# Output projection of an attention block in 14 tiles from a ring of heads, with the low parts of the heads made by GpSimd

### What does this kernel compute?

```python
# x (8, 224, 512), ctx (8, 750, 512), 8 heads of 64
ln = layernorm(_layernorm(x)) * gl + bl
xn = layernorm(ctx) * gm + bm
q, (k, v) = ln @ Wq * 8, split(concat([xn, ln], -2) @ Wkv)
attn = softmax(q @ k.T - max)                 # per batch and head
x1 = x + tanh(g_xattn) * ((attn @ v) @ Wout)
h = square(relu(_layernorm(x1) @ W_fc.T))     # 512 -> 2048
y = h @ W_proj.T                              # 2048 -> 512
out = x1 + tanh(g_ffn) * mean_spikes(y)       # 5 steps of a spiking neuron
```

### What does the change do?

Rows of all batches are now one sequence of 1792 rows, projected in 14 tiles of 128. The heads are kept in a ring of 384 columns: 256 in `oT`, 128 in the first half of `offsets`. In the turns of batches 1 to 6 there are 1, 2, 2, 2, 1 and 2 tiles, in batch 7 two, and two at the end. The loops of all engines are unrolled. GpSimd makes the low parts, by an addition into `on32` and a subtraction. Some turns of maxima, subtractions and the statistics of group 0 stand at other places, and the first load of `zt` waits for twelve tiles.

```diff
-    OUT_ROWS = (P, L - P)
+    OUT_TILES = B * L // P
+    RING = 3 * P
+    OUT_AFTER = [range((b - 1) * L // P if b else 0, b * L // P) for b in range(B + 1)]
+    OUT_SLOT = {i: i - tiles[0] for tiles in OUT_AFTER for i in tiles}
...
+        def ring(at):
+            return (oT, at) if at < 2 * P else (offsets, at - 2 * P)
+        def ring_pieces(b):
+            pieces, lo = [], 0
+            while lo < L:
+                at = (b * L + lo) % RING
+                hi = min(L, lo + (2 * P if at < 2 * P else RING) - at)
+                pieces.append((lo, hi, *ring(at)))
+                lo = hi
+            return pieces
+        def tiles_before(b):
+            return max(0, ((b + 1) * L - 1 - RING) // P + 1)
...
# SyncE
+            sp.wait_ge(wo_mm, OUT_AFTER[NA - 1][-1] + 1)
             load_z(0)
-            residual(NA - 2, False)
+            residual(NA - 1)
...
# TensorE
-                    n = OUT_ROWS[i]
-                    product(bank[i][0:n, :], lambda m, p: oT[:, m, p, i * P:i * P + n],
+                    store, at = ring(i * P % RING)
+                    product(bank[k][:, :], lambda m, p: store[:, m, p, at:at + P],
                             lambda k, p: wo[:, k, p, :], PAIRS).then_inc(wo_mm, 1)
...
             def turn(b):
                 transposes(b + 1, 0)
-                out_projection(b - 1, 0, behind=(kq_done, b * 12 + 11))
+                out_projection(b, 0, behind=(kq_done, b * 12 + 11))
                 transposes(b + 1, 1)
                 max_transposes(b, 2)
-                out_projection(b - 1, 1, behind=(kq_done, b * 12 + 11))
-                max_rows(b, 2)
-                keys_queries(b + 1, 0, (0,), after_out=True)
+                if len(OUT_AFTER[b]) > 1:
+                    out_projection(b, 1, behind=(kq_done, b * 12 + 11))
+                    max_rows(b, 2)
+                    keys_queries(b + 1, 0, (0,), after_out=True)
+                else:
+                    keys_queries(b + 1, 0, (0,), after_out=True)
+                    max_rows(b, 2)
...
             def batch(b, first=False):
                 values(b, 4)
                 values(b, 5)
+                max_transposes(b, 1)
                 keys_queries(b, 2, (2,))
-                max_transposes(b, 1)
+                max_rows(b, 1)
                 values(b, 6)
-                max_rows(b, 1)
                 values(b, 7)
...
                 scores(b + 1, 1, 0)
+                values(b + 1, 2)
                 max_rows(b + 1, 0)
-                values(b + 1, 2)
                 values(b + 1, 3)
...
-            with pe.Fori(1, NA - 1) as b:
+            for b in range(1, NA - 1):
                 batch(b)
...
# ScalarE
-                act.wait_ge(wo_mm, b * 2)
-                act.activation(oT[:, 0, p, 0:L], on32[:, :], ACT.Identity,
-                               bias=shift[:, 2, p, 0:1]).then_inc(ohi_done, 1)
+                if tiles_before(b):
+                    act.wait_ge(wo_mm, tiles_before(b))
+                for lo, hi, store, at in ring_pieces(b):
+                    ins = act.activation(store[:, 0, p, at:at + hi - lo], on32[:, lo:hi], ACT.Identity,
+                                         bias=shift[:, 2, p, 0:1])
+                ins.then_inc(ohi_done, 1)
...
                 kq_hi_parts(b, 2, 2)
-                group_variances(0)
                 exponentials(b, 2)
                 exponentials(b, 3)
+                group_variances(0)
+                copy_scores(b, 2, 0, 1)
                 group_norm(0)
-                copy_scores(b, 2, 0, 1)
                 kq_hi_parts(b, 3, 0)
...
# VectorE
-            def heads_lo(b, p):
-                dve.wait_ge(ohi_done, b * PAIRS + (p + 1))
-                dve.scalar_tensor_tensor(oT[:, 1, p, 0:L], on32[:, :], shift[:, 2, p, 0:1],
-                                         oT[:, 0, p, 0:L].bitcast(F32), ALU.add, ALU.subtract).then_inc(o_done, 1)
...
             def last_batch(b):
...
-                group_moments(0)
                 subtract(b, 2)
                 kq_lo_parts(b, 2, 2)
                 subtract(b, 3)
                 latent_values(b, 6)
                 latent_values(b, 7)
+                group_moments(0)
                 normalise(b, 0)
...
             def turn(b):
...
                 kq_lo_parts(b, 2, 2)
+                subtract(b, 2)
                 latent_values(b, 6)
-                subtract(b, 2)
+                subtract(b, 3)
                 latent_values(b, 7)
-                subtract(b, 3)
...
             def batch(b, first=False, ahead=True):
...
                 normalise(b, 3)
+                folds(b + 1, 1, 1)
                 subtract(b + 1, 0)
-                folds(b + 1, 1, 1)
-                heads_lo(b, 3)
                 subtract(b + 1, 1)
...
# GpSimd
+            def heads_lo(b, p):
+                pool.wait_ge(ohi_done, b * PAIRS + (p + 1))
+                pool.tensor_scalar(on32[:, :], on32[:, :], shift[:, 2, p, 0:1], None, ALU.add).then_inc(o_shifted, 1)
+                pool.wait_ge(o_shifted, b * PAIRS + (p + 1))
+                for lo, hi, store, at in ring_pieces(b):
+                    ins = pool.tensor_tensor(store[:, 1, p, at:at + hi - lo], on32[:, lo:hi],
+                                             store[:, 0, p, at:at + hi - lo].bitcast(F32), ALU.subtract)
+                ins.then_inc(o_done, 1)
...
                 denominators(b, 1)
+                heads_lo(b, 0)
...
                 denominators(b, 2)
+                heads_lo(b, 1)
                 if not last:
                     denominators(b, 3)
+                heads_lo(b, 2)
+                heads_lo(b, 3)
```

More of the change, by code:

```diff
@@ L77, in flamingo_block @@
     AT = [sum(ROWS[:t]) for t in range(TILES)]
-    OUT_ROWS = (P, L - P)
+    OUT_TILES = B * L // P
+    RING = 3 * P
+    OUT_AFTER = [range((b - 1) * L // P if b else 0, b * L // P) for b in range(B + 1)]
+    OUT_SLOT = {i: i - tiles[0] for tiles in OUT_AFTER for i in tiles}
+    SLOT_TILES = [[i for i in range(OUT_TILES) if OUT_SLOT[i] == s] for s in range(2)]
+    OUT_COUNT = {i: SLOT_TILES[OUT_SLOT[i]].index(i) + 1 for i in range(OUT_TILES)}
     XW = 1024
@@ L91, in flamingo_block @@
     assert 4 * P + 2 * CT == T and CT <= P and XS + KEYS + XO <= XW and HALF == 4 * P and D == 512
+    assert all(len(tiles) <= 2 for tiles in OUT_AFTER) and OUT_TILES * P == B * L
     assert 0 < LAST_TG <= TG // 2 and DC == 4 and LAST_TG % P == 0 and GROUPS == 4
@@ L331, in flamingo_block @@
         o_done = sem("o_done")
+        o_shifted = sem("o_shifted")
         wo_mm = sem("wo_mm")
@@ L402, in load_tile, with load_residual @@
                 sp.dma_start(xin[0:ROWS[t], t, :], tile_src(b, t)).then_inc(x_in[t], 16)
-            def load_residual(b, i):
-                n = OUT_ROWS[i]
-                sp.dma_start(xres[0:n, i, :], x[b, i * P:i * P + n, :]).then_inc(res_in[i], 16)
+            def load_residual(i):
+                s = OUT_SLOT[i]
+                sp.dma_start(xres[:, s, :], x_flat[i * P:(i + 1) * P, :]).then_inc(res_in[s], 16)
             def refill(b):
@@ L413, in refill, with residual @@
                         load_tile(b + 1, t)
[L415 to L424, removed]
+            def residual(b):
+                for i in OUT_AFTER[b]:
+                    s, n = OUT_SLOT[i], OUT_COUNT[i]
+                    sp.wait_ge(x1_done[s], n + 1)
+                    sp.dma_start(x1_dram[i * P:(i + 1) * P, :], xres[:, s, :]).then_inc(x1_out[s], 16)
+                    sp.wait_ge(x1_out[s], n * 16)
+                    if n < len(SLOT_TILES[s]):
+                        load_residual(SLOT_TILES[s][n])
             def load_weight(i, w, at):
@@ L451, in _ @@
             sp.dma_start(gate_in[:, 1:2], g_ffn).then_inc(small_in, 16)
-            for i in range(2):
-                load_residual(0, i)
+            for s in range(2):
+                load_residual(SLOT_TILES[s][0])
             refill(0)
-            with sp.Fori(1, NA - 1) as b:
+            for b in range(1, NA - 1):
                 refill(b)
-                residual(b - 1, False)
+                residual(b)
             def load_z(g):
                 sp.dma_start(zt[:, 0:NT[g], :], group_rows(x1_dram, g)).then_inc(zt_in, 16)
+            sp.wait_ge(wo_mm, OUT_AFTER[NA - 1][-1] + 1)
             load_z(0)
-            residual(NA - 2, False)
+            residual(NA - 1)
             def load_fin(g):
@@ L505, in _ @@
                 load_piece(n)
-            residual(NA - 1, True)
+            residual(NA)
             load_fin(0)
@@ L567, in keys_queries @@
                         pe.wait_ge(kq_done, b * 12 + 10)
-                    elif n < 2 and after_out:
-                        pe.wait_ge(x1_done[n], b)
+                    elif n < 2 and after_out and n < len(OUT_AFTER[b - 1]):
+                        pe.wait_ge(x1_done[n], OUT_COUNT[OUT_AFTER[b - 1][n]] + 1)
                     else:
@@ L584, in values @@
                     if after_out:
```

(48 more changed lines are left out.)

### What does the profiler show before the change?

The page is one execution under the profiler, slowest core; times in us unless marked ns, Lnnn a source line. Parts: engine busy times, 40 slices in busy tenths (PEclk is TensorE's granted clock), DMA queues, the critical chain, the costliest instruction groups (busy, mean ns, idle before and its releaser), DMA issues.

```text
span 1034.8 us, 18568 instructions
## 1 busy us (share of the span) xinstructions
PE 1020.8 (99%) x6887; PEld 836.3 (81%) x6887; DVE 717.4 (69%) x1155; ACT 576.1 (56%) x1117; POOL 310.9 (30%) x289
## 2 busy tenths in 40 slices
PE   6999999999999999999999999999999999999998
PEld 5878778878877887887877787777788888998888
DVE  6599988887997897888799687879434323343342
ACT  5668476567457647656745764466546433455520
POOL 5444543445335344344533534344000000000000
PEclk9999999999999999999999999999999999999999
DMA  6402001200300300120030020132430000200111
GB/s 199 137 1 78 1 1 37 78 1 0 113 0 0 111 2 0 39 73 0 0 113 0 0 76 0 36 93 61 150 122 21 1 1 21 102 1 21 41 61 42
DMA packets 32231, 47.53 MB, mean 46 GB/s; under 512 B 2617, under 2 KB 11849, under 8 KB 32185
## 3 DMA queue, kind: packets, MB, share of 16 engines
q1 hardware_dynamic: 32132, 46.87, 14.6%
q10 hardware_dynamic: 53, 0.04, 0.0%
HBM read 39.56 MB, written 7.34 MB: 45 GB/s over the span
## 4 chain that ended last, share of the span: by engine, by line
PE 95%; DVE 3%; DMA 1%; issue 1%; ACT 0%; SPq 0%; DVEq 0%
PE work L531 40%; PE work L690 14%; PE score L703 14%; PE heads_out L640 10%; PE score L614 9%; PE score L546 2%; PE heads_out L652 1%; PE score L960 1%; PE work L857 1%; DVE top L1502 1%; DMA vals<-in_L_xattn_Wkv 1%; DVE on L1586 1%; DVE probs L1538 1%; PE maxes L627 0%; PE heads_out L531 0%
## 5 line engine op out<-in xcount | busy, mean ns | idle before, releaser
L2017 POOL TENSOR_TENSOR dsum<-dsum,probs 128x448 f32<-128x448 f32 (+1 forms) x186 | 220.5, 1185 | 14.6
L531 PE MATMUL work<-wv,xT 128*128 128x512 f32 (+2 forms) x768 | 185.8, 397 | 0.5 <-DVE kst L1551 0.5
L531 PEld LDWEIGHTS work<-wv,xT 128*128 128x128 f32 (+2 forms) x768 | 137.8, 183 | 37.5 <-issue 2.3
L531 PE MATMUL work<-xT,wk 128*128 128x512 f32 (+3 forms) x708 | 166.8, 387 | 0.0
L690 PE MATMUL work<-zT,wf 128*128 128x512 f32 (+1 forms) x768 | 164.1, 364 | 0.0
L1099 ACT ACTIVATE probs<-score 128x448 f32<-128x448 f32 (+2 forms) x256 | 119.2, 549 | 69.7 <-PE score L614 69.7
L690 PEld LDWEIGHTS work<-zT,wf 128*128 128x128 f32 x768 | 131.5, 189 | 23.0 <-issue 0.7
L531 PEld LDWEIGHTS work<-xT,wk 128*128 128x128 f32 x708 | 129.3, 188 | 24.5 <-DVE qst L1556 0.4
L1538 DVE TENSOR_TENSOR probs<-probs,maxes 128x1792 f32<-128x1792 f32 x64 | 128.4, 2017 | 1.1
L2014 POOL TENSOR_TENSOR dsum<-probs 128x448 f32<-128x448 f32 x31 | 35.7, 1150 | 275.8 <-ACT probs L1105 275.8
L703 PE MATMUL score<-hT,wp 128*128 128x512 f32 (+1 forms) x576 | 117.4, 354 | 0.0
(11 more groups left out here) (209 smaller groups left out, 1336.4 us busy)
## 6 DMA issues: line engine op xcount, KB each, us to landing
xin<-in_ctx SPq DMA_DIRECT2D x28, 256.0 KB, 4.0
neuron<-in_L_ffn_W_fc SPq DMA_DIRECT2D x16, 256.0 KB, 3.1
neuron<-in_L_ffn_W_proj SPq DMA_DIRECT2D x16, 256.0 KB, 3.2
xin<-in_ctx SPq DMA_DIRECT2D x14, 238.0 KB
xin<-in_x SPq DMA_DIRECT2D x14, 224.0 KB, 6.9
zt<-x_scratch SPq DMA_DIRECT2D x3, 1024.0 KB, 5.4
fin<-x_scratch SPq DMA_DIRECT2D x3, 1024.0 KB, 5.6
out<-fin SPq DMA_DIRECT2D x10, 256.0 KB, 2.1
```

Of the source, the lines that this page charges most:

```text
L531: mm = pe.matmul(bank, lhs(i, k), rhs(j, k), start=(n == 0), stop=(n == len(passes) * chunks - 1))
L2017: pool.tensor_tensor(total[0:ROWS[t]], total[0:ROWS[t]], tile(t), ALU.add).then_inc(dchain if t < TILES - 1 else dsum_done, 1)
```

### What were the times without the change?

| what | value |
| --- | --- |
| time, median of 3 runs | 1036.13 us (1036.07 to 1037.49) |
| the profiled execution: its own time / its span | 1036.59 us / 1034.8 us |
| granted clock of TensorE, mean | 0.998 |
| TensorE busy between 160 and 250 us | 90.00 us |
| VectorE, ScalarE, GpSimd busy, share of the span | 69%, 56%, 30% |
| VectorE, ScalarE, GpSimd busy between 160 and 250 us | 75.42, 55.59, 39.13 us |
| first read of `zt` by VectorE's statistics | 665.3 us |
| first normalisation of `zt` by ScalarE | 674.9 us |
| first transposes of `zt` by TensorE | 687.7 us |

### What did the forecast say?

The prediction took TensorE, busy for 99% of the span, to bound the kernel wherever the change acts. Its sum was 1036.1 - 5.7 + 1.5 + 1.3 + 0.5 = 1033.7 us, with a range of 1030.0 to 1037.5.

### What happened to the run time?

New time over old: 1.0083, so slower.

The kernel with the change took 1044.62 us (median of 4 runs, 1043.88 to 1046.05) against 1036.57 us of the kernel before beside it: a ratio of 1.0083, 95% interval 1.0070 to 1.0096. It is slower by 8.0 us by the medians and by 8.6 us by the ratio, though TensorE has 24 matmuls less. The profiled execution took 1046.05 us, the longest of the four; its span is 1044.0 us, 9.2 us more than before.

The account below looks back on a forecast made before the run.

Parts of the forecast that it names:

- Unrolling alone returns nothing: All loops: TensorE is busy for 99% of the span, through loop turns and their seams, so unrolling should return nothing.
- Two tiles less give 5.7 us: Projection: sixteen output tiles become fourteen, a 96-row tile costing as much as a 128-row one; 24 matmuls less, about 5.7 us.
- The end costs 1.5 us more: End of attention: GpSimd's two steps, 0.6 us each, two heads in series and handovers add about 1.5 us before the projection.
- The first 512 rows of the feed-forward block (group 0) come later and cost 1.3 us: Group 0's load waits for tiles 10 and 11, using up most slack; ScalarE's high parts queue behind it: about 1.3 us.
- VectorE waits for GpSimd in the turns, part of 0.5 us: Turns: VectorE may wait for GpSimd before normalising, and one-tile turns have less to cover a late VectorE: about 0.5 us.
- The way to the other side: Last batch's scores and maxima 4 us later, GpSimd holding VectorE half a microsecond in six turns: about 1039 us; slower: 0.20.

### Why was the prediction wrong?

The prediction was 1033.7 us, faster by 2.4; measured were 1044.62 us, slower by 8.0 (ratio 1.0083). The main cause, a term that the sum put at nothing, is the one move of order between the last part of one batch and the next: TensorE's transpose of the row maxima behind a tile of values, and VectorE's first subtraction behind a fold. Alone in the kernel before it cost 5.5 us (ratio 1.0053, interval 1.0037 to 1.0070), 4.6 us by the lengths of the turns; put back in the kernel after it gave 4.4 us by those lengths (ratio 1.0083 to 1.0043). The second cause is GpSimd's low parts at the end of the attention, 3.8 us where the sum had 1.5. The third is the gain of two tiles less, 2.5 us where the sum had 5.7.

- *Unrolling alone returns nothing.* Held. With the moved maxima put back, turns (the stretch of one batch) with two tiles took 86.14 to 86.17 us unrolled, against 86.13 in the loop.
- *Two tiles less give 5.7 us.* Missed. The step took the whole work removed for time gained, and the half microsecond that the sum held for the turns with one tile and for GpSimd together was too small for what they gave back, 3.2 us. A 128-row tile costs what a 96-row tile did (medians of 393 and 392 ns a matmul), but with the maxima put back the two turns with one tile were shorter by only 0.8 and 1.7 us, 2.5 together. TensorE came early to a bank that VectorE had not yet read (0.47 us idle each time, for `xres`, the gated residual), later to scores whose folds were not done (1.89 us for a half of the scores that took 1.51), and in the first of them to maxima of the next batch (0.78 us idle, for qmax).
- *The end costs 1.5 us more.* The mechanism was right and the size too small. With the last batch's low parts alone given back to VectorE the time fell from a ratio of 1.0043 to 1.0005, and the end by 3.8 us. Of that 2.3 us are the wait in front of the projection, 2.69 us after against 0.40 before: GpSimd's steps took 1.31 and 0.68 us for one pair, 0.85 and 0.74 us for the next, where the estimate had 0.6 for each, and VectorE took 0.46 us for the whole. The other 1.5 us had no place in the sum: the first tile behind the wait took 4.6 us instead of 3.0, as the granted clock fell in the profiled execution.
- *The first 512 rows of the feed-forward block (group 0) come later and cost 1.3 us.* Held in size. With VectorE making the last batch's low parts, the stretch from the transposes of group 0 to those of group 1 took 107.39 us, 1.4 more than the 105.97 of before; TensorE waited there 0.60 us more for `rmax` (the row maxima) and 0.76 us for `top` (the folds of the scores). In the kernel after, ScalarE's normalisation of group 0 stood in front of the high part of the keys, which began at 687.70 us, 4.1 us ahead of the transposes, and before at 682.67 us, 5.1 us ahead. That this is the cause is read from the traces: the later load and the moved statistics and variances of group 0 were not put back apart. Before and after:

```profile
682.67 0.68 ACT L1126 ACTIVATE kst<-work,shift 128x496 fp32r<-128x496 f32 x1
```

```profile
682.95 1.85 ACT L1130 ACTIVATE probs<-score 128x448 f32<-128x448 f32 x4 [0.46 <-PE score L639]
684.66 2.94 ACT L1245 ACTIVATE zt<-zt,nmr,rstd 128x512 f32<-128x512 f32 x4
...
687.70 0.68 ACT L1157 ACTIVATE kst<-work,shift 128x496 fp32r<-128x496 f32 x1
```

- *VectorE waits for GpSimd in the turns, part of 0.5 us.* Did not happen. With GpSimd's low parts alone in the kernel before, the turns kept their 86.13 us. With the ring, it is the other way round: low parts on VectorE lengthened four of five turns of the kernel after by 0.5 to 1.4 us.
- *The way to the other side* (4 us more by a late group 0, and half a microsecond in each of six turns by GpSimd) named the wrong causes. Six stretches from turn to turn did lose 0.5 to 0.8 us each, but by the placement of the maxima.

Also put at nothing in the sum: the maxima of pair 1 (the second pair of heads), moved ahead of the values, made TensorE wait 1.16 us for qmax in the first batch, where VectorE does 2.5 us of statistics in between. From the first wait for `kst` (44.80 us before, 45.23 after) to turn 0 it is 38.21 us before and 39.54 after; with these orders put back, among others, it is 38.15 and the wait is gone.

The sum as measured: 1.3 us in the first batch, 4.4 us by the row maxima, -2.5 us by the two tiles, 1.4 us by group 0, 3.8 us by GpSimd and the clock, together 8.4 us against 8.0 by the medians and 8.6 by the ratio. All of them come from lengths of single traces, good to some tenths; the 3.8 us agree with the timed ratios of 1.0043 and 1.0005. Whether the waits in the one-tile turns can be placed away was not tried. With the row maxima put back and VectorE at the last batch, what is left of the change costs as much as it gives: a ratio of 1.0005, interval 0.9996 to 1.0014.

### What carries over to other kernels?

An engine that is busy for 99% of the span is still fed by others: a transpose of 0.3 us that another engine waits for is not free to go behind a 3 us tile, for the delay passes through two in-order lists and comes back as idle time at a buffer far from it. So follow each moved instruction to who waits for it, before adding up what was removed. Work given to a slower engine should be judged stage by stage: here it was free or a help in the turns and cost 3.8 us at the end, where each pair waits for the last, and one exception for the last batch took those 3.8 us back.

### What did the runs show of the hardware?

A short wait of TensorE can cost more than itself. The granted clock of the kernel after, in two stretches of its trace (busy time of PE, PEld, DVE, ACT and POOL, then the granted clock, the share of DMA and GB/s):

```profile
733.00:737.00 4.00, 3.83 (x11) 3.08 (x12) 1.87 (x3) 3.11 (x6) 0.12 (x1) 0.66 0.62 195
737.00:741.00 4.00, 4.00 (x17) 3.21 (x17) 2.38 (x4) 0.00 (x0) 0.00 (x0) 0.92 0.18 68
```

In the three runs where TensorE had waited 2.7 us for GpSimd (the kernel after, the one with only the row maxima put back, the one with GpSimd's low parts alone), part of the matmuls behind the wait ran at the lower level of 1.2 GHz (a granted clock of 0.50 from 735 to 737 us in the kernel after) and the first tile took 4.6 us; in the five with a wait of 0.3 to 0.4 us there it took 3.0 to 3.1 us at a clock of 1.00. The wait does not bring the fall in every execution: of the eleven timed with GpSimd's low parts alone in the kernel before, six had a mean clock of 1.000, which a fall of that length would have lowered to 0.998. And it can come elsewhere: in the profiled execution of the kernel before, TensorE waited 1.4 and 0.6 us at the start, and the clock was 0.50 from 14 to 16 us, which is why its mean was 0.998 too. The Trainium skill, "TensorE: Matmul & The Clock Gate", section "What's actually happening", says that the throttled clock is the default and that activity releases it. These traces agree in so far as the clock fell behind a stretch without matmuls and was back at 1.00 from 738 us, with TensorE busy since 733 us; what state is the default, no run here shows.

GpSimd's step of one input with an operand per partition, 128x224 in place, took 0.84 to 1.68 us over the 32 of the kernel after, median 0.85; the last two took 1.31 and 0.85 us, and the subtractions of two inputs behind them 0.68 and 0.74 us, against 0.46 us of VectorE for both steps in one. The Trainium skill, "GPSIMD Engine Reference", section "4.1 Engine selection", puts elementwise work of two inputs at about half of VectorE's speed and that of one input roughly at line rate; here the step of one input was the slower one both times, and the measurement decides.
